# The state space layer's input projection as split float32r products, with the float32 weights reloaded for the last block

**Profiler page.** One profiled execution on the slowest core, in us unless ns is written; L12 is line 12 of the kernel. 1 busy time (PEld: TensorE's weight loads), 2 busy tenths in 40 slices (PEclk: granted clock), 3 DMA queues, 4 the chain that ended last, 5 costly groups with the idle time before them and its releaser, 6 DMA issues.

```text
span 860.4 us, 19561 instructions; the slowest of 8 cores (853.2 to 860.4 us)
## 1 busy us (share of the span) xinstructions
PE 783.1 (91%) x7864; PEld 648.1 (75%) x7864; DVE 643.9 (75%) x1462; ACT 390.0 (45%) x851; POOL 342.8 (40%) x318
## 2 busy tenths in 40 slices
PE   3579979999999999999899999999899989998875
PEld 3448767888788887887778878888788878776764
DVE  6856776668865798698886899589967897656565
ACT  4833581343803547242834466252923474231241
POOL 3145335433344243526255443444264534444111
PEclk9769998888888999999999999999999999999997
DMA  8300000000000000000000000000000000000000
GB/s 231 101 1 2 3 0 14 2 2 2 0 26 2 2 2 13 14 2 2 1 26 1 3 1 26 2 2 2 1 26 2 2 2 1 14 2 1 13 1 12
DMA packets 9671, 12.00 MB, mean 14 GB/s; under 512 B 2160, under 2 KB 7792, under 8 KB 9328
## 3 DMA queue, kind: packets, MB, share of 16 engines
q1 hardware_dynamic: 9584, 10.77, 4.2%
HBM read 8.67 MB, written 2.10 MB: 13 GB/s over the span
## 4 chain that ended last, share of the span: by engine, by line
PE 65%; DVE 16%; ACT 11%; issue 4%; POOL 3%; DVEq 1%; DMA 0%; POOLq 0%; ACTq 0%
PE bank L536 9%; PE bank L548 8%; PE bank L553 7%; PE bank L678 6%; PE bank L633 5%; PE bank L566 5%; DVE y L1530 3%; PE bank L644 3%; PE bank L655 3%; PE bank L490 3%; PE bank L709 3%; PE bank L666 3%; POOL Hst L2233 2%; ACT y L1124 2%; PE bank L700 2%
## 5 line engine op out<-in xcount | busy, mean ns | idle before, releaser
L1530 DVE SCALAR_TENSOR_TENSOR y<-raw,w_conv,y 128x256 f32<-128x256 f32 x288 | 127.6, 514 | 5.2 <-ACT y L1124 5.1
L548 PE MATMUL bank<-Pb,kv 64*64 64x256 f32 x768 | 107.7, 401 | 2.9 <-issue 1.8
L2233 POOL TENSOR_TENSOR Hst<-Hst,expG 128x1024 f32<-128x1024 f32 x32 | 63.2, 1975 | 77.9 <-PE bank L553 76.0
L1613 DVE TENSOR_TENSOR Pb<-bank,M 128x512 f32<-128x512 f32 x96 | 65.4, 687 | 38.3 <-PE bank L536 38.0
L2199 POOL TENSOR_TENSOR qE<-qT,expG 128x512 f32<-128x512 f32 x32 | 40.6, 1270 | 107.9 <-ACT qT L1141 106.5
L548 PEld LDWEIGHTS bank<-Pb,kv 64*64 64x64 f32 x768 | 47.9, 137 | 41.9 <-issue 23.9
L536 PE MATMUL bank<-x,kT 128*128 128x256 f32 x256 | 71.7, 406 | 1.5 <-DVE x L1620 1.2
L2161 POOL TENSOR_TENSOR ln_rs<-ln_ve,half_neg 128x2 f32<-128x2 f32 x36 | 26.1, 726 | 107.7 <-DVE ln_ve L1492 107.2
L2199 POOL TENSOR_TENSOR x2E<-x,expG 128x512 f32<-128x512 f32 x32 | 40.9, 1278 | 67.5 <-DVE x L1620 66.4
L1187 ACT ACTIVATE xfT<-bank 128x512 f32<-128x512 f32 x21 | 12.6, 599 | 121.1 <-PE bank L456 121.0
L566 PE MATMUL bank<-kv,Kw 64*64 64x128 f32 (+1 forms) x976 | 62.8, 281 | 0.9 <-POOL Kw L2221 0.9
(11 more groups left out here) (239 smaller groups left out, 1895.5 us busy)
## 6 DMA issues: line engine op xcount, KB each, us to landing
xin<-in_x SPq DMA_DIRECT2D x8, 256.0 KB, 2.7
out_x<-xres SPq DMA_DIRECT2D x7, 256.0 KB, 2.2
w_o<-in_w_o SPq DMA_DIRECT2D x1, 1024.0 KB, 8.2
w_in<-in_w_in SPq DMA_DIRECT2D x1, 1024.0 KB, 10.1
expG<-in_w_qkv SPq DMA_DIRECT2D x3, 256.0 KB, 5.0
oT<-in_w_qkv SPq DMA_DIRECT2D x3, 256.0 KB, 5.4
w_out<-in_w_out SPq DMA_DIRECT2D x1, 512.0 KB, 10.5
M<-in_head_rows SPq DMA_DIRECT2D x1, 384.0 KB, 6.6
```

What stands on the lines that cost most here:

```text
L548: mm = pe.matmul(psum(use)[hs, p * REP * CT:(p + 1) * REP * CT], kv[hs, p, t, m, :], Pb[hs, Pi, p * REP:(p + 1) * REP, :], start=p == 0, s ...
L1530: dve.scalar_tensor_tensor(acc[:, e, :], src[:, first + e, i:i + BT], weights[:, tile + e, i:i + 1], acc[:, e, :], ALU.mult, ALU.add).then ...
L1613: dve.tensor_tensor(Pb[:, i], psum(use)[:].rearrange("s (i t) -> s i t", i=NT), M[:, :, t * CT:(t + 1) * CT], ALU.mult).then_inc(free_sem( ...
L2233: pool.tensor_tensor(Hst[:, (t + 1) % 2], Hst[:, t % 2], dec, ALU.mult).then_inc(h_decayed.sem, 1)
```

**Timings so far.**

| before | |
|---|---|
| median of 3 runs | 862.55 us (862.42 to 863.14) |
| profiled execution | 862.58 us, span of its slowest core 860.4 us (cores 853.2 to 860.4) |
| TensorE busy | 783.1 us (91%), 7864 matmul records |
| VectorE / ScalarE / GpSimd busy | 643.9 (75%) / 390.0 (45%) / 342.8 us (40%) |
| chain that ended last | TensorE 65%, VectorE 16%, ScalarE 11% |
| `ssm_in`, L678, 128x256 f32 | 224 records, 53.9 us busy |
| `xf_out`, L1187, ScalarE 128x512 | 599 ns each |
| `weigh`, L1613, VectorE 128x512 out of PSUM | 687 ns each |

**Reference program.**

```python
x_proj = jnp.einsum('btd,ed->bte', x, W_in)          # 256 -> 1024
x_input, x_gate = jnp.split(x_proj, 2, axis=-1)
xc = conv(x_input, conv_w, 4 taps, causal) + conv_b
u = jax.nn.silu(xc)
Bu = jnp.einsum('btc,sc->bts', u, W_B)
h = 0.95 * h + 0.05 * Bu[t]                            # a scan over t
y = jnp.einsum('bts,cs->btc', hs, W_C) + D_param * u
y = y * jax.nn.silu(x_gate)
y = jnp.einsum('btc,dc->btd', y, W_out)
return _layernorm(y + x, ln_gamma, ln_beta)
```

**Change tried.** For blocks 0 to 6, `ssm_in` becomes three float32r products of high and low parts, as in `qkv`. The weights land in `uT` and `sg` and are split once, by ScalarE (high) and VectorE (low). Each block's input is split straight from PSUM, by ScalarE (`x3_high`, in place of `xf_out(3, l)`) and VectorE (`x3_low`). The last block keeps its float32 halves; its weights are loaded a second time, into `M`, on the queue of the stores, between the store of block 6 and those of block 7. `yT` now is `uT`. The order lists of all engines and the tables of banks are other ones too; of those, one stretch of TensorE's list is shown.

```diff
-        w_in = sb("w_in", [P, DK, 2 * INNER])
+        w_in_hi = sb("w_in_hi", [P, DK, 2 * INNER], F32R)
+        w_in_lo = sb("w_in_lo", [P, DK, 2 * INNER], F32R)
...
+        x3_hi = sb("x3_hi", [P, DK, BT], F32R)
+        x3_lo = sb("x3_lo", [P, DK, BT], F32R)
...
-        yT = sb("yT", [P, NE, BT])
+        yT = uT
...
+        w_in_stage = [t[:].rearrange("p e t -> p (e t)").unsqueeze(1) for t in (uT, sg)]
+        w_in_again = M[:].rearrange("p i t -> p (i t)").rearrange("p (k c) -> p k c", k=DK)
...
             for m in range(NBLK - 3, NBLK):
+                if m == NBLK - 1:
+                    sp.wait_ge(*drained(("S3", NC - 1), m))
+                    sp.dma_start(w_in_again, a["w_in"]).then_inc(w_in_back.sem, 16)
                 store(m, m % 2)
...
                 use = ("in", u)
                 pe.wait_ge(*drained(("xt", 3), m))
                 pe.wait_ge(*fill(use, m))
+                if m == 0:
+                    pe.wait_ge(*w_in_ready.at(0, DK))
+                parts_ = [(w, x, k) for k in range(DK) for w, x in
+                          ((w_in_lo, x3_hi), (w_in_hi, x3_lo), (w_in_hi, x3_hi))]
                 for e in range(2):
-                    for k in range(DK):
-                        c = (2 * u + e) * P
-                        mm = pe.matmul(psum(use)[:, e * BT:(e + 1) * BT], w_in[:, k, c:c + P], xfT[:, k, 1:1 + BT],
-                                       start=k == 0, stop=k == DK - 1)
+                    c = (2 * u + e) * P
+                    for i, (w, x, k) in enumerate(parts_):
+                        mm = pe.matmul(psum(use)[:, e * BT:(e + 1) * BT], w[:, k, c:c + P], x[:, k, :],
+                                       start=i == 0, stop=i == len(parts_) - 1)
                 mm.then_inc(full_sem(use), 1)
...
                 use, x = ("hin", u, h), xf_half(h)
+                pe.wait_ge(*w_in_back.at(0, 16))
...
-                        mm = pe.matmul(psum(use)[:, e * P:(e + 1) * P], w_in[:, k, c:c + P], x[:, k, 1:1 + P],
+                        mm = pe.matmul(psum(use)[:, e * P:(e + 1) * P], w_in_again[:, k, c:c + P], x[:, k, 1:1 + P],
...
                 transposes(("xt", 3), l, xn, 3)
+                s1(3, m)
                 s2(2, m)
                 ssm_in(0, l)
                 ssm_in(1, l)
+                qkv(1, n)
+                ssm_in(2, l)
+                qkv(0, n)
                 ssm_in(3, l)
-                s1(3, m)
-                qkv(1, n)
-                qkv(0, n)
-                ssm_in(2, l)
                 o(1, m)
...
+            def x3_high(m):
+
+                act.wait_ge(*filled(("xt", 3), m))
+                act.activation(x3_hi[:], psum(("xt", 3))[:].rearrange("p (k t) -> p k t", k=DK), ACT.Copy)\
+                   .then_inc(x3_split.sem, 1)
+
+            def split_in_high():
+
+                act.wait_ge(*loaded(w_late))
+                for k in range(DK):
+                    act.activation(w_in_hi[:, k:k + 1], w_in_stage[k], ACT.Copy).then_inc(w_in_split.sem, 1)
...
+            def split_in_low():
+
+                for k in range(DK):
+                    dve.wait_ge(*w_in_split.at(0, k + 1))
+                    dve.tensor_tensor(w_in_lo[:, k:k + 1], w_in_stage[k], w_in_hi[:, k:k + 1], ALU.subtract)\
+                       .then_inc(w_in_ready.sem, 1)
+
+            def x3_low(m):
+
+                dve.wait_ge(*x3_split.at(m, 1))
+                dve.tensor_tensor(x3_lo[:], psum(("xt", 3))[:].rearrange("p (k t) -> p k t", k=DK), x3_hi[:], ALU.subtract)\
+                   .then_inc(free_sem(("xt", 3)), 1)
...
                 weigh("S3", 2, 1, m)
+                x3_low(l)
+                weigh("S1", 0, 3, m)
                 weigh("S2", 1, 2, m)
...
```

More of the change, by code:

```diff
@@ L55 @@
 FIRST_USES = [
[1 row of a table removed]
+    [(0, "gate"), (0, ("qkv", 2)), (0, ("kt", 0)), (0, ("gbc", 0)), (0, ("mask", 0)), (0, ("A1", 2)), (1, "gate"),
      (0, ("O", 1)), (1, ("qkv", 2)), (0, ("Hs0", 3)), (1, ("kt", 0)), (1, ("gbc", 0)), (1, ("mask", 0))],
[3 rows of a table removed]
[L61 to L71, removed]
+    [(0, "xt1"), (0, ("gbc", 1)), (0, ("mask", 1)), (0, ("Hs1", 0)), (1, "xt1"), (0, ("Hs0", 1)), (0, ("Hs1", 2)),
+     (1, ("gbc", 1)), (1, ("mask", 1))],
[5 rows of a table added]
+     (1, ("mask", 2))],
+    [(0, "gcol"), (0, ("S1", 1)), (0, ("A2", 1)), (0, ("S1", 3)), (0, ("O", 3)), (1, "gcol"), (0, ("bc", 3)),
+     (0, "wo")],
+    [(0, "bz"), (0, ("qkv", 0)), (0, ("qkv", 5)), (0, ("gbc", 3)), (0, ("mask", 3)), (0, ("A1", 0)), (0, ("A2", 0)),
+     (0, ("S3", 0)), (1, "bz"), (1, ("qkv", 0)), (0, ("A2", 2)), (0, ("S3", 2)), (0, ("S3", 3)), (1, ("qkv", 5)),
+     (1, ("gbc", 3)), (1, ("mask", 3))],
+    [(0, ("qkv", 3)), (0, ("Hs1", 1)), (0, ("Hs0", 2)), (0, ("S2", 3)), (1, ("qkv", 3)), (0, ("bc", 2)),
      (0, ("bc", 1))],
@@ L75 @@
 STEADY_USES = [
-    [(1, ("S2", 0)), (1, ("S3", 1)), (2, ("in", 1)), (1, ("O", 1)), (0, ("qkv", 2)), (1, ("Hs0", 3)), (0, ("kt", 0)),
-     (2, ("xt", 4)), (0, ("gbc", 0)), (0, ("mask", 0))],
[8 rows of a table removed]
+    [(3, ("v", 4)), (2, ("xt", 2)), (0, "gate"), (1, ("A1", 2)), (2, ("xt", 3)), (1, ("O", 1)), (2, "bu"),
+     (0, ("qkv", 2)), (1, ("Hs0", 3)), (0, ("kt", 0)), (0, ("gbc", 0)), (0, ("mask", 0))],
+    [(1, ("Hs1", 0)), (0, "xt1"), (1, ("Hs0", 1)), (2, ("in", 2)), (1, ("Hs1", 2)), (0, ("gbc", 1)),
+     (0, ("mask", 1))],
[6 rows of a table added]
      (1, ("bc", 3)), (1, "wo")],
[1 row of a table removed]
-     (0, ("qkv", 5)), (0, ("gbc", 3)), (0, ("mask", 3))],
-    [(1, ("A1", 0)), (1, ("A1", 1)), (1, ("S2", 1)), (2, ("in", 2)), (1, ("Hs0", 2)), (2, ("y", 0)), (2, "out"),
-     (0, ("kt", 1)), (1, ("bc", 2)), (1, ("bc", 1))],
[1 row of a table added]
+     (1, ("S3", 2)), (2, "out"), (1, ("S3", 3)), (0, ("qkv", 5)), (0, ("gbc", 3)), (0, ("mask", 3))],
+    [(2, ("r", 2)), (1, ("Hs1", 1)), (1, ("Hs0", 2)), (1, ("S2", 3)), (0, ("qkv", 3)), (2, ("xt", 4)),
+     (1, ("bc", 2)), (1, ("bc", 1))],
 ]
 LAST_USES = [
[11 rows of a table removed]
[L105 to L109, removed]
[3 rows of a table added]
+     (7, ("hxt", 3, 0)), (7, ("hy", 0)), (7, ("hout", 1)), (7, ("hxt", 4, 1))],
[3 rows of a table added]
+     (7, ("hbc", 1, 0)), (7, ("hxt", 2, 0)), (7, ("hk", 2, 1)), (7, ("hbu", 1)), (7, ("hout", 0))],
+    [(7, ("S2", 1)), (7, ("S1", 2)), (7, ("S3", 1)), (6, ("in", 1)), (7, ("A1", 3)), (6, ("y", 0)), (7, ("Hs1", 3)),
+     (7, ("hin", 1, 0)), (7, ("hxt", 4, 0)), (7, ("hr", 4, 1))],
+    [(7, ("S1", 1)), (6, ("k", 2)), (7, ("A2", 1)), (7, ("S1", 3)), (6, ("y", 1)), (7, ("O", 3)), (7, ("hxt", 2, 1)),
+     (7, ("hr", 2, 1)), (7, ("hin", 0, 0)), (7, ("hin", 0, 1)), (7, ("hin", 1, 1)), (7, ("hv", 4, 0))],
[3 rows of a table added]
+     (7, ("hwo", 0)), (7, ("hxt", 3, 1)), (7, ("hbu", 0)), (7, ("hv", 4, 1))],
 ]
@@ L262, in hybrid_block_kernel @@
         x_split = stage("x_split", 2)
+        x3_split = stage("x3_split", 1)
+        w_in_split = stage("w_in_split", 0)
+        w_in_ready = stage("w_in_ready", 0)
+        w_in_back = stage("w_in_loaded_again", 0)
         s_exp_a = stage("exp_a_ready", 0)
@@ L824, in first_steps @@
                 gates(0)
+                qkv(2, 0)
+                qkv(0, 0)
                 qkv(1, 0)
-                qkv(0, 0)
-                qkv(2, 0)
+                qkv(3, 0)
                 spread("gbc", g3, 1, 0)
-                qkv(3, 0)
+                kv_transposes("kt", kT, 1, 1, 0)
                 kv_transposes("kt", kT, 0, 1, 0)
-                qkv(4, 0)
-                kv_transposes("kt", kT, 1, 1, 0)
-                qkv(5, 0)
                 decay_columns(0)
-                kv_transposes("vt", vT, 1, 2, 0)
                 pe.wait_ge(*tables_ready.at(0, 4))
@@ L838, in first_steps @@
                 spread("gbc", g3, 0, 0)
+                qkv(5, 0)
+                qkv(4, 0)
+                kv_transposes("vt", vT, 0, 2, 0)
                 spread("gbc", g3, 3, 0)
+                kv_transposes("vt", vT, 1, 2, 0)
                 spread("gbc", g3, 2, 0)
                 add_mask(0, 0)
+                add_mask(2, 0)
                 add_mask(1, 0)
                 add_mask(3, 0)
-                add_mask(2, 0)
-                kv_transposes("vt", vT, 0, 2, 0)
                 s1(0, 0)
+                s1(1, 0)
                 a1(0, 0)
@@ L854, in first_steps @@
                 s2(1, 0)
+                transposes("xt1", 1, xn1, 1)
                 o(0, 0)
+                s1(2, 0)
                 new_state(1, 0)
-                s1(2, 0)
-                transposes("xt1", 1, xn1, 1)
                 a2(1, 0)
@@ L863, in first_steps @@
                 qkv(0, 1)
+                s1(3, 0)
+                qkv(1, 1)
+                s2(2, 0)
                 o(1, 0)
-                s2(2, 0)
-                s1(3, 0)
                 new_state(2, 0)
-                qkv(1, 1)
                 qkv(2, 1)
@@ L882, in first_steps @@
                 head_means(0)
+                decay_columns(1)
                 qkv(4, 1)
```

(198 more changed lines are left out.)

108 lines of the change are left out of this document (51 added, 57 removed), and 45 rows, old and new, of tables (FIRST_USES, LAST_USES, STEADY_USES).

**Forecast.** TensorE, busy 91% of the span, was taken to bound the kernel where the change acts; about 1.3 us gained per block, 9.1 us over seven blocks, all reaching the end, gave 853.5 us, range 847 to 859.5 us.

**Effect.** The kernel now needs 1.6% more time.

The changed kernel takes 875.57 us (868.89 to 877.24) where the kernel before takes 862.33 us in the same comparison: ratio 1.0156, interval 1.008 to 1.0232. It is slower, by 13.2 us; 853.5 us was predicted.

What follows compares the result with a forecast made beforehand.

Steps and rivals of the forecast that it cites:

- a few microseconds either way: Order lists of all engines: reordering them could shift the time by a few microseconds, faster or slower.
- The product's price: Input projection on TensorE: 48 float32r products at 0.12 us, 5.74 us a block, replace 16 float32 matmuls taking 7.27 us.
- the 1.3 us of the sum: Input projection: gain per block of about 1.3 us, after allowing some 0.2 us for overlap at the old pieces' ends.
- all of it reaches the end: Seven blocks' projection gain, 9.1 us, lies on TensorE's own chain and so was expected to shorten the whole kernel.
- the 9.1 us: Input projection of seven blocks: total gain expected from the float32r product, about 1.3 us a block.
- what is added lies beside the chain: Each block: VectorE's 0.69 us subtraction and ScalarE's 0.60 us copy stay off TensorE's chain; an added small product gives the split time.
- The strongest way to a slower kernel: Each block: late split idles TensorE about 1.3 us, lowered clock costs about 1.6 us more; 874 us; slower had chance 0.05.
- The second load of the weights: Last block: load starts at 809.4 us, lands at 819.5, just in time for the half projection at 822.0 us.

Runs made afterwards that it cites:

- the first experiments: Four kernels against 859.76 us before: new product in old lists 862.07; new lists with old product 889.01; change with old start lists 864.05; change with another transpose bank 868.53.
- the change on another bank: The change, but the third layer's transposes (xt 3) write a bank drained early, after Hs0 1, not that of A1 2: 868.53 us against 859.76 us before.

**Why the prediction was wrong.**

853.5 us was forecast, 875.57 us was measured, against 862.33 us before.

**The main cause: the order lists.** The prediction gave the reordered lists "a few microseconds either way" and left them out of the sum. That term was the largest of all. With the new order lists and bank tables and the old float32 product the kernel took 877.63 us where the kernel before took 863.17 us: ratio 1.0163 (1.0143 to 1.0183), as much as the whole change's 1.0156. On cores of like granted clock it is 868.7 against 858.8 us. Compared on one such core of each, the 10.8 us of difference lie in the start, up to the first attention output, 127.06 against 118.76 us, and in the six whole steps, 596.06 against 593.11 us, while the tail behind them has 145.70 against 146.16 us. In the start TensorE has its first projections in another order, and later waits longer for VectorE's values times beta (`kv`, 4.7 and 3.9 us instead of 3.3 and 2.0); it idles 39.5 us instead of 32.8 us ahead of the first attention output. With the old lists of the start put back into the change that output came at 121.9 to 124.2 us instead of 125.9 to 128.1 us. Of the whole change's 13.2 us, 7 to 8 us stand on cores of like clock (866.2 against 858.9 us where the change was run again); the rest lies in the tail of the slowest cores, at a lower clock.

**The product's price was nearly right.** A float32r product takes 0.119 us, and a step at full clock has 1.0 to 1.1 us less busy time on TensorE, in the old lists and in the new, against the 1.3 us of the sum.

**That all of it reaches the end was wrong.** This step failed by itself, without the lists. With the product alone in the old lists the kernel took 862.07 against 859.76 us on one chip, and 858.1 against 858.8 us on cores of like clock on another: nothing like the 9.1 us. A step at full clock lost 1.00 us of busy time and got 1.33 us more idle time. TensorE was near the bound by its busy share, but at the state update it is VectorE's list that is the bound: GpSimd's decay of the state starts 1.6 us earlier against VectorE's convolution, runs beside it in 3.92 instead of 2.34 us, and ends 1.8 us after it as before; VectorE, which must take the state next, makes `Pb`, the weighed scores that TensorE multiplies next, no earlier, and TensorE waits 1.05 us for it in a step. The Trainium skill, page "SBUF — State Buffer", section "Who interferes with whom", says that a VectorE instruction with two inputs in SBUF contends with a GpSimd instruction that reads SBUF. The trace agrees: the decay takes 1.91 us by itself. In steps at a clock of 0.81 the product does pay (108.73 to 105.29 us with the product alone), probably because the slower TensorE is behind VectorE again there; that reason was not tested. In the new lists it pays in part: on cores of like clock the whole change is 7.3 us behind the kernel before, and the lists alone, on another chip, 9.9 us.

**That what is added lies beside the chain was wrong too, by little.** To give the split its time one small product of the recurrence was put ahead of another in TensorE's list, and VectorE needs the other's result: it makes the next weighed scores 2.16 us behind the ones before them instead of 1.37, and waits 0.41 us for TensorE after its subtraction is done. Up to the `Pb` that TensorE waits for, this stretch of VectorE's list is 0.3 us longer (18.05 us with the split and this order added to the old kernel, 17.78 us before), and a full-clock step with it: 95.13 us before, 95.41 us with the split and the old product, 95.46 us with the split and the new product, though TensorE is busy for 1.3 us less with the new one. So in the old lists, at full clock, VectorE's list sets the step, and the product's saving buys nothing.

**The strongest way to a slower kernel named the time, not the way.** It put 874 us down to a late split and a fall of the clock after the gap; that it came near 875.57 us is luck. The split was not late: TensorE waited 0.2 us in all for VectorE's subtraction. The clock did fall, but after a wait that was there already, 1.4 to 2.0 us in each step ahead of a product that spreads scales over the partitions. One such fall took the clock to 0.50 (1.2 GHz) for some 3 us and made eight products 1.64 us longer. But falls are no mark of the new product: from 200 to 725 us the eight cores of a trace had 27 of them before, 30 and 32 with the product alone on two chips, 27 and 6 with the new lists alone, and 20 and 24 with the whole change. The second load of the weights came in time for the last block, 6.4 us early, as forecast.

**What stays open.** The slowest cores lose a further 7.9 us in the tail: 151.3 us at a mean clock of 0.87, where another core of the same execution needs 143.4 us at 0.96, no more than the kernel before (143.8). There the clock is at 0.81 of full from about 809 us to the end, but for falls to 0.50. A core with such a low mean clock (0.9245 or less) was there in all 4 executions with the lists alone, in 13 of 14 with the change, in 4 of 23 before, in 2 of 6 with the product alone, and in 6 of 11 with the split alone. On the chip of the first experiments it was there in 5 of 6 with the lists alone, in 1 of 7 before, and in none of 16 with the product alone, with the change on the old lists of the start, or with the change on another bank. So it goes with the lists more than with the product, though the change on another bank, which has nearly all of the new lists, showed none; what sets it off was not settled. Two kernels are missing: the change with only the tail's lists put back, and the product in the old lists with that small product left in its old place, were not tried.

**What to carry to other kernels.**

A busy share of 91% does not make every microsecond of an engine worth one: look at the next in-order engine where the saved time ends, and ask whether the value that is needed there comes earlier too, and whether the change itself makes it later. New order lists are a change of their own, to be timed alone with the old arithmetic; here they cost 9.9 us on cores of like clock, more than the 9.1 us that the product was to gain. Compare cores of like granted clock, part by part, before a total is explained.

**What the runs showed of the hardware.**

The granted clock has a level between its two: in the first traces of before and after a core spends about 162 us at 0.81, from 125 to 134 us after its own start on (two cores of before from 21 us on), and returns to full clock while TensorE is as busy as ever (98% of a step at 0.81, 97% of one at 1.00). On another chip the same level came in pieces of 4 to 15 us in nearly each step. The Trainium skill, page "TensorE: Matmul & The Clock Gate", section "Seeing it yourself", tells of a peak-current limit at 13/16 that takes the whole die once three of its cores run dense matmuls, and holds while the load lasts. The level agrees. The rest does not here: the stretch ended under load, and with the lists alone only two cores of a die had the second stretch in the tail. The measurement decides.

Waits of like length do not cost the same: 1.78 us of idle TensorE left the clock at 1.00 in one step, 1.75 us took it to 0.50 for some 3 us in the kernel with the split product, and made eight products of 1.99 us into 3.63 us. In the new lists, at one place of the step, 1.43 us of idle TensorE with the old product left the clock at 1.00 (1.99 us for the eight products behind), and 1.42 us with the split product took it to 0.50 (3.05 us). The split product is not needed for it: in the kernel before each core has 1 to 6 such falls.

GpSimd can all but stand still beside VectorE: the decay, 1.91 us by itself, began 2.14 us ahead of the end of six `scalar_tensor_tensor` on two inputs in SBUF, and still took 1.78 us behind them.
